# A 12-sublayer perceiver: Layer 2 self-attention from multiplied-out weights, and the weighted context of the gated cross-attention in column tiles

### What is the reference?

```python
# layer 1: x = x + gated(layernorm(x), ctx), ctx (64, 257, 256); cut to the direction that changes
q = x @ Wq_c.T + bq_c
w = softmax((q @ (ctx @ Wk_s.T + bk_s).T) / 16)
c2s = w @ (ctx @ Wv_s.T + bv_s)          # each of the 64 sequences attends to its own 257 rows
# s2c: the other direction, then a sigmoid gate mixes c2s and s2c
...
# layer 2: x = x + attn(layernorm(x)), Wq, Wk, Wv (512, 256), Wo (256, 512)
qr, qi = _complex_proj(hidden_states, Wq, bq)
kr, ki = _complex_proj(hidden_states, Wk, bk)
vr, vi = _complex_proj(hidden_states, Wv, bv)
scores = (jnp.einsum('bsd,btd->bst', qr, kr) + jnp.einsum('bsd,btd->bst', qi, ki)) * scale
w = jax.nn.softmax(scores, axis=-1)
o_r = jnp.einsum('bst,btd->bsd', w, vr)
o_i = jnp.einsum('bst,btd->bsd', w, vi)
out = jnp.stack([o_r, o_i], axis=-1).reshape(*hidden_states.shape[:-1], 2 * dim)
return jnp.einsum('bse,de->bsd', out, Wo) + bo
```

### What does the change do?

In l1a the kernel multiplies the weights first, once: m = Wq^T Wk (256 x 256), n_vo = Wv^T Wo^T (256 x 256), and from the biases u, w, a scalar, and one output bias. Per tile it then makes t = m applied to xn, z = xn n_vo, scores t xn plus the bias terms, and the output directly as the unnormalised probabilities times z, in four 32 x 32 diagonal tiles of TensorE; the division by the sum moves into the last addition. The layer norm runs one tile further ahead, and the loop takes two tiles per round. In l0x the weighted context is made in natural form, with 32 columns of probabilities as the stationary operand of one of four column tiles and 256 columns of context streamed; VectorE adds row 257 (loaded once for each token, 128 rows) while it copies the result out, and two transposes turn it. fold_queries moves ahead of latent_attention. Cut to its core, long removed blocks (they stand in the listing above) to their first line:

```diff
+        m, n_vo = sb("m", [P, C, D]), sb("n_vo", [P, C, D])
+        u, w = sb("u", [P, C]), sb("w", [P, C, S])
+        bias_product = sb("bias_product", [1, S])
+        bv_rows, output_bias = sb("bv_rows", [P, CE, P]), sb("output_bias", [P, D])
+        xn, xnT = sb("xn", [P, D]), sb("xnT", [P, 2, C, P])
+        tT, z = sb("tT", [P, C, P]), sb("z", [P, 2, D])
...
+        def all_turns(engine, turn):
+
+            steady = NT - 2 - AHEAD
+            for i in range(-AHEAD, 2):
+                turn(i, i % 2)
+            with engine.Fori(0, steady // 2) as g:
+                turn(g * 2 + 2, 0)
+                turn(g * 2 + 3, 1)
+            for i in range(2 + steady // 2 * 2, NT):
+                turn(i, i % 2)
...
+            def over_features(dst, lhsT, rhs):
+                for e in range(CE):
+                    last = nc.tensor.matmul(dst, lhsT(e), rhs(e), start=(e == 0), stop=(e == CE - 1))
+                return last
+
+            def chunk(c):
+                return slice(c * P, c * P + P)
+
+            def products():
+                for c in range(C):
+                    last = over_features(ps_m[:, c, :], lambda e: wq[:, e, chunk(c)], lambda e: wk[:, e, :])
+                last.then_inc(s["m_ready"], 1)
+                for c in range(C):
+                    over_features(ps_u[:, c:c + 1], lambda e: wk[:, e, chunk(c)], lambda e: bq[:, e:e + 1])
+                    over_features(ps_w[:, c, :], lambda e: wq[:, e, chunk(c)],
+                                  lambda e: bk[:, e:e + 1].broadcast_to([P, S]))
+                last = over_features(ps_c, lambda e: bq[:, e:e + 1], lambda e: bk[:, e:e + 1].broadcast_to([P, S]))
+                last.then_inc(s["vectors_ready"], 1)
+                for c in range(C):
+                    last = over_features(ps_n[:, c, :], lambda e: wv[:, e, chunk(c)], lambda e: wo[:, e, :])
+                last.then_inc(s["n_ready"], 1)
+
+            def output_bias_product():
+                pe.wait_ge(s["bv_spread"], 1)
+                pe.wait_ge(s["vectors_kept"], 1)
+                over_features(ps_bo, lambda e: bv_rows[:, e, :], lambda e: wo[:, e, :]).then_inc(
+                    s["output_bias_ready"], 1)
+
             def turn_xn(n):
                 after(pe, s["xnT_ready"], n - 1)
                 pe.wait_ge(s["xn_ready"], n)
                 for c in range(C):
-                    last = nc.tensor.transpose(ps_t[:, c * P:c * P + P], xn[:, c * P:c * P + P], ident)
+                    last = nc.tensor.transpose(ps_t[:, chunk(c)], xn[:, chunk(c)], ident)
                 last.then_inc(s["xn_turned"], 1)
 
-            def queries_and_keys(n):
+            def projections(n, slot):
                 pe.wait_ge(s["xnT_ready"], n)
-                for k, dst in (("q", ps_q), ("k", ps_k)):
...
+                after(pe, s["tT_ready"], n - 1)
+                for oc in range(C):
+                    for c in range(C):
+                        last = nc.tensor.matmul(ps_q[:, oc, :], m[:, c, chunk(oc)], xnT[:, slot, c, :],
+                                                start=(c == 0), stop=(c == C - 1))
+                last.then_inc(s["t_ready"], 1)
+                after(pe, s["z_kept"], n - 1)
                 for c in range(C):
-                    last = nc.tensor.matmul(ps_v[:], xnT[:, c, :], wt["v"][:, c, :], start=(c == 0), stop=(c == C - 1))
-                last.then_inc(s["v_ready"], 1)
-
-            def scores(n):
+                    last = nc.tensor.matmul(ps_z, xnT[:, slot, c, :], n_vo[:, c, :], start=(c == 0), stop=(c == C - 1))
+                last.then_inc(s["z_ready"], 1)
+
+            def scores(n, slot):
 
                 after(pe, s["exp_ready"], n - 1)
-                pe.wait_ge(s["qT_ready"], n)
-                wait(pe, s["kT_ready"], n)
-                for b in range(BT):
-                    at = slice(S * b, S * b + S)
-                    for c in range(CE):
-                        last = nc.tensor.matmul(ps_s[at, :], qT[:, c, at], kT[:, c, at],
-                                                start=(c == 0), stop=(c == CE - 1))
+                pe.wait_ge(s["tT_ready"], n)
+                nc.tensor.matmul(ps_s, core.table("ones")[0:1, :], bias_product[:], start=True, stop=False,
+                                 skip_group_check=True)
+                for c in range(C):
+                    for b, at in batches():
+                        nc.tensor.matmul(ps_s[at, :], xnT[:, slot, c, at], w[:, c, :], start=False, stop=False,
+                                         skip_group_check=True, tile_position=(0, S * b))
+                for c in range(C):
+                    for b, at in batches():
+                        last = nc.tensor.matmul(ps_s[at, :], tT[:, c, at], xnT[:, slot, c, at], start=False,
+                                                stop=(c == C - 1), skip_group_check=True, tile_position=(0, S * b))
                 last.then_inc(s["scores_ready"], 1)
 
-            def weighed_values(n):
...
+            def weighed_rows(n, slot):
                 after(pe, s["x_done"], n - 1)
-                pe.wait_ge(s["oT_ready"], n)
-                for c in range(CE):
-                    last = nc.tensor.matmul(ps_y[:], oT[:, c, :], wo[:, c, :], start=(c == 0), stop=(c == CE - 1))
+                pe.wait_ge(s["z_kept"], n)
+                wait(pe, s["probs_turned"], n)
+                for b, at in batches():
+                    last = nc.tensor.matmul(ps_y[at, :], probsT[at, :], z[at, slot, :], start=True, stop=True,
+                                            tile_position=(S * b, S * b))
                 last.then_inc(s["y_ready"], 1)
 
-            def turn(i, now, ahead, ahead2):
-                if ahead and not now:
+            def turn(i, par):
+                if is_turn(i, -AHEAD):
                     core.wait_for_pack(pe)
-                if now:
...
+                    products()
+                if there(i, 0):
+                    scores(i + 1, par)
+                if there(i, 2):
                     turn_xn(i + 3)
-                if now:
-                    output(i + 1)
-
-            staged_tiles(pe, turn)
+                if is_turn(i, -2):
+                    output_bias_product()
+                if there(i, 1):
+                    if is_turn(i, -1):
+                        pe.wait_ge(s["m_kept"], 1)
+                        pe.wait_ge(s["n_kept"], 1)
+                    projections(i + 2, 1 - par)
+                if there(i, 0):
+                    weighed_rows(i + 1, par)
+
+            all_turns(pe, turn)
...
+            def keep_t(n):
 
                 after(act, s["scores_ready"], n - 1)
-                for k, dst, src in (("q", qT, ps_q), ("k", kT, ps_k)):
...
+                act.wait_ge(s["t_ready"], n)
+                for c in range(C):
+                    last = nc.scalar.activation(tT[:, c, :], ps_q[:, c, :], ACT.Identity, bias=u[:, c:c + 1])
+                last.then_inc(s["tT_ready"], 1)
+
+            def keep_z(n, slot):
+
+                after(act, s["y_ready"], n - 2)
+                act.wait_ge(s["z_ready"], n)
+                nc.scalar.copy(z[:, slot, :], ps_z).then_inc(s["z_kept"], 1)
...
+            def turn(i, par):
+                if is_turn(i, -AHEAD):
                     core.wait_for_pack(act)
-                if now:
+                    keep_products()
+                if there(i, 2):
+                    keep_xnT(i + 3, par)
+                if there(i, 0):
                     exps(i + 1)
-                if ahead:
...
+                if is_turn(i, -1):
+                    act.wait_ge(s["vectors_kept"], 1)
+                if there(i, 1):
+                    keep_t(i + 2)
+                    keep_z(i + 2, 1 - par)
+
+            all_turns(act, turn)
...
+            def keep_products():
+                dve.wait_ge(s["vectors_ready"], 1)
+                nc.vector.tensor_copy(bias_product[:], ps_c)
+                nc.vector.tensor_copy(u[:], ps_u)
+                nc.vector.tensor_copy(w[:], ps_w).then_inc(s["vectors_kept"], 1)
+                dve.wait_ge(s["n_ready"], 1)
+                nc.vector.tensor_copy(n_vo[:], ps_n[:]).then_inc(s["n_kept"], 1)
...
-            def probabilities(n):
+            def turn_probs(n):
                 dve.wait_ge(s["exp_ready"], n)
+
+                after(dve, s["y_ready"], n - 1)
+                nc.vector.transpose(probsT[:], probs[:]).then_inc(s["probs_turned"], 1)
+
+                after(dve, s["x_done"], n - 1)
                 nc.vector.reciprocal(rinv[:], rsum[:]).then_inc(s["inv_ready"], 1)
-                dve.wait_ge(s["inv_ready"], n)
...
 
             def add_output(i, n):
                 dve.wait_ge(s["y_ready"], n)
                 dve.wait_ge(s["x_biased"], n)
-                nc.vector.tensor_tensor(core.x[:, i, :], ps_y[:], x_plus_bo[:], ALU.add).then_inc(s["x_done"], 1)
-
-            def turn(i, now, ahead, ahead2):
-                if now:
```

(222 more changed lines are left out.)

45 lines of the change are left out of this document (6 added, 39 removed).

### What did one profiled run look like?

One profiled execution on the slowest core, in us unless ns is written; L12 is line 12 of the kernel. 1 busy time (PEld: TensorE's weight loads), 2 busy tenths in 40 slices (PEclk: granted clock), 3 DMA queues, 4 the chain that ended last, 5 costly groups with the idle time before them and its releaser, 6 DMA issues. The chain is left out here.

```text
span 3837.7 us, 108088 instructions
## 1 busy us (share of the span) xinstructions
PE 3525.5 (92%) x40262; PEld 2848.0 (74%) x40262; DVE 2169.3 (57%) x7197; ACT 1500.0 (39%) x4462; POOL 943.1 (25%) x1510
## 2 busy tenths in 40 slices
PE   7998888999989679999997999989999999998899
PEld 6886776777778468887786777778666578886776
DVE  3444622565544478888782556557533466666755
ACT  2222432555544223333332555556211155554522
POOL 0000211233321143343341333234311011111242
PEclk9887999999999689999999999989899999999899
DMA  5333323412100200000004111100611331110233
GB/s 178 119 113 115 160 96 121 90 55 60 55 17 0 115 2 2 3 2 2 2 2 99 44 43 40 46 5 1 217 46 45 100 63 38 38 38 7 64 102 114
DMA packets 168711, 236.39 MB, mean 62 GB/s; under 512 B 14248, under 2 KB 144296, under 8 KB 166632
## 3 DMA queue, kind: packets, MB, share of 16 engines
q1 hardware_dynamic: 161632, 214.11, 18.8%
q0 software_dynamic: 6816, 18.69, 1.3%
HBM read 211.78 MB, written 38.94 MB: 65 GB/s over the span
## 5 line engine op out<-in xcount | busy, mean ns | idle before, releaser
L3098 POOL TENSOR_TENSOR l1fu_second_weighed<-l1fu_second,l1fu_parts 128x256 bf16<-128x256 bf16 x384 | 254.8, 691 | 426.9 <-DVE l1fu_second L3342 426.9
L3161 PE MATMUL l1fu_ps_y<-l1fu_key_out,l1fu_weighed 128*128 128x256 f32 x1024 | 271.4, 411 | 2.8 <-DVE l1fu_weighed L3351 2.4
L3150 PEld LDWEIGHTS l1fu_ps_u<-l1f_xnT_all,l1fu_key_in 128*128 128x128 f32 x2048 | 246.3, 192 | 11.7 <-issue 6.7
L3150 PE MATMUL l1fu_ps_u<-l1f_xnT_all,l1fu_key_in 128*128 (+1 forms) x2048 | 246.7, 275 | 0.0
L3161 PEld LDWEIGHTS l1fu_ps_y<-l1fu_key_out,l1fu_weighed 128*128 128x128 f32 x1024 | 195.0, 200 | 35.6 <-DVE l1fu_weighed L3351 6.6
L3223 ACT ACTIVATE l1fu_act_out<-l1fu_ps_u 128x512 f32<-128x512 f32 x128 | 76.4, 597 | 285.1 <-PE l1fu_ps_u L3150 285.1
L3351 DVE TENSOR_TENSOR l1fu_weighed<-l1fu_act_out,l1fu_plane 128x512 f32<-128x512 f32 x128 | 92.1, 719 | 122.0 <-ACT l1fu_act_out L3223 95.1
L3337 DVE TENSOR_TENSOR l1fu_first<-l1fu_index,l1fu_counted 128x1024 bf16<-128x1024 bf16 x128 | 157.4, 1230 | 2.2
L3140 PE MATMUL l1fu_ps_p<-l1fu_second_weighed,l1fu_first 64*128 64x32 bf16 x6144 | 116.3, 193 | 39.7 <-POOL l1fu_second_weighed L3098 38.0
L3140 PEld LDWEIGHTS l1fu_ps_p<-l1fu_second_weighed,l1fu_first 64*128 64x128 bf16 x6144 | 101.7, 96 | 59.8 <-issue 48.2
L980 ACT ACTIVATE l3x_scores<-l3x_scores,l3x_minus_big 128x257 f32<-128x257 f32 x256 | 129.0, 511 | 3.8 <-DVE l3x_minus_big L1068 3.8
(11 more groups left out here) (681 smaller groups left out, 8710.4 us busy)
## 6 DMA issues: line engine op xcount, KB each, us to landing
rows_by_expert<-in_zeros_dram SPq DMA_DIRECT2D x1, 17544.0 KB
l0x_ctxT<-in_ctx_T_dram SPq DMA_DIRECT2D x32, 514.0 KB, 4.4
l0x_ctx_rows<-in_ctx_dram SPq DMA_DIRECT2D x64, 256.0 KB
l0f_w<-in_L_ffn_w_dram SPq DMA_DIRECT2D x16, 1024.0 KB, 4.9
l1x_ctx_sb<-in_ctx_T_dram SPq DMA_DIRECT2D x64, 256.0 KB, 2.8
l2x_ctx_sb<-in_ctx_T_dram SPq DMA_DIRECT2D x64, 256.0 KB, 2.8
l3x_ctx_sb<-in_ctx_T_dram SPq DMA_DIRECT2D x64, 256.0 KB, 2.8
l1x_mask_raw<-in_mask_int_dram SPq DMA_DIRECT2D x16, 514.0 KB, 3.9
```

Of the source, the lines that this page charges most:

```text
L3098: last = nc.gpsimd.tensor_tensor(second_weighed[:, k % 2, part], second[:, k % 2], parts[:, 1 - par, part, TC * k:TC * k + TC].unsqueeze(2 ...
L3150: last = nc.tensor.matmul(ps_u[:, k % 2, j, :], key_in[:, c, JS * k + j, :], xnT_all[:, c, bass.ts(tile, P)], start=(c == 0), stop=(c == C ...
L3161: last = nc.tensor.matmul(ps_y, weighed[:, k % 2, j, :], key_out[:, JS * k + j, :], start=(k + j == 0), stop=(k == K - 1 and j == JS - 1))
```

### What were the times without the change?

| | |
|---|---|
| time, median of 3 runs | 3844.17 us (3834.64 to 3850.38) |
| profiled execution | 3839.51 us, span 3837.7 us |
| TensorE matmul busy over the span | 92% |
| VectorE, ScalarE, GpSimd busy over the span | 57%, 39%, 25% |
| l0x, 180 to 240 us: TensorE busy, granted clock, DMA | 59.38 of 60 us, 0.84, 118 GB/s |
| l1a, 1180 to 1210 us: TensorE busy, granted clock | 30.00 of 30 us, 1.00 |
| l1a scores (L1245), one tile, 32 passes | 0.90 us |
| l1a transposes (L1217), one tile, 4 passes | 0.38 us |
| l0x row 257 (L1557, L1571), one tile | 0.38 us, 0.68 us |
| 360 to 420 us: DMA | 214 GB/s |

### What did the forecast say?

The prediction took TensorE to set the pace in both stages. Gains of 78 us (gated stage) and 68 us (self-attention), less 5 us for the weight products, made 141 us: 3844 - 141 = 3703 us, range 3655 to 3755 in 8 of 10 cases.

### Did it help?

Faster: a run takes 4.1% less time than it did.

The changed kernel takes 3682.13 us (median of 8 runs, 3676.55 to 3685.58) against 3842.05 us before (8 runs): a ratio of 0.9585, 95% interval 0.957 to 0.9599, 160 us less. The profiled execution has a span of 3680.5 us, 157.2 us less than before.

What follows compares the result with a forecast made beforehand.

Steps and rivals of the forecast that it cites:

- the 16 passes in four column tiles: Gated stage: the weighted context as 16 passes of 256 columns, whose column tiles overlap, taken at 1.1 us.
- The two transposes: Gated stage: two transposes come in on TensorE and cost 0.45 us a tile.
- The wait for VectorE in front of the gate's transposes: Gated stage: VectorE adds row 257 before the gate's arithmetic, so the gate transposes wait about 1 us.
- two products that would run at full clock again: Gated stage: products behind the narrow passes were taken to run at low clock; about 1.5 us a tile comes back.
- the 6.3 us of passes taken away: Gated stage: the 32 weighted-context passes, 5.40 us, with the pieces for row 257 before them, about 6.3 us a tile.
- the new tile: Layer 2 self-attention: a tile goes from 9.16 to 4.6 us, saving 4.5 us on each of 15 tiles, 68 us.
- The weighted rows in four diagonal tiles: Layer 2 self-attention tile: 0.5 us if the diagonal tiles overlap, 1.9 us if not.
- The 0.4 us put down for gaps: Layer 2 self-attention tile: gaps on TensorE take 0.4 us.
- the 34 narrow score passes: Layer 2 self-attention tile: scores with bias terms in 34 narrow passes take 0.95 us.
- the transposes and t: Layer 2 self-attention tile: transposes take 0.4 us, and t in 8 passes 1.0 us.
- The one-off products: Layer 2 self-attention: 60 to 80 passes, about 11 us, mostly in the stage's idle start; net 5 us lost.
- The feared half clock through both stages: Narrower tiles keep TensorE at half clock: self-attention tile near 9 us, gated 24 us, kernel about 3900 us; slower 0.02.

### Why was the prediction right?

**The result.** The forecast was 3703 us; measured were 3682 us, within the range of 3655 to 3755. The main cause of the gain of 160 us is less time on TensorE, which before had hardly a gap in either stage: the self-attention of layer 2 went from 9.16 to 3.41 us a tile, which with its start and end is 84.9 us, and the gated cross-attention from 20.33 to 15.51 us a tile, 71.1 us. Each was also run alone: the gated part alone made the kernel 81.1 us faster, the self-attention alone 87.2 us. The forecast had 78 us for the gated part and 63 us for the self-attention, so two errors of opposite sign stand behind the total.

**The gated stage: the sum nearly held (forecast 5.2 us a tile, measured 4.82).** The forecast took 1.1 us for the 16 passes in four column tiles, from a score product of the same shape; they take 1.00. With all 128 columns as the stationary operand, and so no column tiles (which leaves out the separation of the sequences), the same passes took 3.52 us and the kernel 39 us more. The Trainium skill, page "TensorE: Matmul & The Clock Gate", section "Part 3: Packing small matmuls — row/col tiling", measures 2.38x for three column tiles with 512 columns streamed, 0.79 of the three. The trace agrees in kind: the four here, with 256 columns, give 3.52 / 1.00 = 3.5x, 0.88 of the four. The two transposes cost 0.22 us, not 0.45. The wait for VectorE in front of the gate's transposes, forecast at 1 us, is 1.24 us. What holds c2s up is read from the trace: VectorE works without a break from the addition of row 257 to the end of c2s (163.42 to 167.83 us), the gate's reciprocal of 1.75 us among it, and that reciprocal used to run beside the 5.4 us of narrow passes. No run with another order was made. The forecast left out a second wait: before the weighted context TensorE idles 0.58 us in place of 0.21. All in all TensorE works 6.48 us less per tile (the forecast's terms give 6.3), but is idle for 1.87 us in place of 0.21, where the forecast allowed for 1 us more.

**Most of this stage's gain could be had from the clock, and the forecast booked only half of that.** It took 1.5 us a tile for two products that would run at full clock again; they gave 0.9 and 0.7. But the narrow passes themselves ran at half clock for 3.4 of their 5.2 us. With the streams of the old form widened from 32 to 128 columns, four times the work in the same number of passes (this too leaves out the separation of the sequences), the tile fell from 20.33 to 17.02 us and the kernel by 52.7 us. So 3.3 of the 4.8 us a tile can be had from the clock alone, without one pass less. In the forecast that part was hidden in the 6.3 us of passes taken away, and so the sum came out nearly right: it was made of measured times, which need no cause. The Trainium skill, same page, section "What's actually happening", says that the clock gate follows how busy TensorE has been. Busy in the sense of the profile does not explain the trace: the clock fell to 0.52 and 0.51 with a matmul in flight all the time from 155.20 to 164.50 us. The explanation that a stage without idle time lowers the clock has fallen: the widened form was busy 59.37 of 60 us at a clock of 1.00. What it is in the narrow form that lets the clock fall is not shown; the widened run changed only the number of streamed columns.

**The self-attention: right in kind, too small in size (forecast 68 - 5 = 63 us, measured 84.9).** The mis-sized term is the new tile, forecast at 4.6 us, which is 3.41. The weighted rows in four diagonal tiles were given 0.5 us if they overlap and 1.9 if not, and the sum took a value between. They overlap: 8 passes of 256 columns in 0.56 us, where a full-width pass of 256 columns takes 1.89 / 8 = 0.24 us. This is read from the time of the passes; no run took the diagonal tiles out. The 0.4 us put down for gaps does not exist, since t, the transposes and z fill the time in which ScalarE and VectorE make the probabilities, and the 34 narrow score passes take 0.72, not 0.95 us. The middle value, the gaps and the scores make 1.0 of the 1.2 us; the transposes and t, each 0.1 us shorter than forecast, make the rest.

**The one-off products: the net cost came out near, by another way.** The forecast put 60 to 80 passes at about 11 us, mostly in the idle start of the stage, and a net loss of 5 us. They are 80 passes and hold TensorE for about 15 us, from 1055.00 to 1068.31 us and from 1069.57 to 1071.37; the first 4.4 us run at a granted clock of 0.50, where TensorE had idled just before. The idle start covers little of this, since TensorE used to begin the first tile 4.4 us after the last x of the stage before. The first tile's projections therefore start 18.48 us after that x, in place of 5.64: 12.8 us later. Because every tile is shorter, the tiles that fill the pipeline give most of it back, and the first output product starts 23.2 us after that x in place of 20.2, 3.0 us later. So the 84.9 us are some 85 us from 15 steps from tile to tile, less 3.0 us at the start, and 2.9 us more at the end, where the last output product of before ran at a clock of 0.53.

**What did not come.** The feared half clock through both stages did not occur: 0.99 in the gated stage and 1.00 in the tiles of the self-attention, although 0.95 of such a tile's 3.41 us are spent in passes in narrow tiles. The DMA, forecast at 167 GB/s, moved 149 over the stage, and no wait of TensorE in this stage is put down to it.

### What carries over to other kernels?

Look at the granted clock inside a stage before counting its passes: a stretch of full-size stationary operands with few streamed columns can run at half clock and leave it to the products behind (3.3 of 20.33 us a tile here). Swapping the operands, so that the wide one streams and the narrow one is stationary in column tiles, removed that cost and most of the passes' own time. When a stretch on TensorE becomes short, look at what another engine did beside it: here the gate's reciprocal on VectorE came onto the path. Products of weights that are made once are paid once (12.8 us at the start of the stage here) and pay back on every tile (5.75 us each), the tiles that fill the pipeline too. When a sum holds an "if they overlap" term, price both cases rather than take the middle.

### What did the runs show of the hardware?

- In the gated stage's tile TensorE's clock fell from 2.4 to 1.2 GHz about 1.7 us into 32 float32 passes of 32 columns on full-size stationary operands, with matmuls in flight all the time, and rose again about 7 us later, behind two products of 256 columns. The same passes with 128 columns kept it at 2.4 GHz, and took 3.84 us in place of 5.40.
- Four diagonal 32 x 32 tiles ran 8 passes of 256 columns in 0.56 us, four 128 x 32 column tiles 16 such passes in 1.00 us. Both come to about 0.06 to 0.07 us a pass, against 0.22 to 0.24 for passes of 256 columns on full-size stationary operands.
